# A selective-scan and spiking-neuron kernel: softplus in one ScalarE instruction, its four blocks in one step, the image loop written out

## The chip, the core and the metric

The kernel runs on one core of a Trainium2 chip. Its engines have queues of their own and meet only at semaphores: TensorE (PE) multiplies matrices into PSUM, VectorE (DVE), ScalarE (ACT) and GpSimd (POOL) work on tiles of 128 partitions, SyncE (SP) issues the transfers. The metric is the device time of one execution in microseconds (us), lower is better; the kernel before is given as the median of three runs.

## The reference, cut to what matters

Input x is 8 images of 48 x 48 positions with 256 channels. All is float32.

```python
def block0(x):                       # x: group-normed image, L = 2304 positions
    xh, z = split(x @ W_in)          # 512 inner channels each
    xc = depthwise_conv3x3(xh)
    dt_r, Bp, Cp = split(xc @ W_xproj)            # 8, 16, 16 columns
    dt  = softplus(dt_r @ W_dt + b_dt)            # 512 channels
    dtN = dt @ W_dtN + b_dtN                      # 16 states
    A   = -exp(A_log)                             # 16 numbers
    for t in range(L):                            # h: 512 channels x 16 states
        h = exp(dt[t][:, None] * A) * h + (dtN[t] * Bp[t])[None, :] * xc[t][:, None]
        y[t] = h @ Cp[t] + Dskip * xc[t]
    y = (y - mean(y)) / sqrt(var(y) + 1e-5) * ln_g + ln_b     # over the 512 channels
    return (y * silu(z)) @ W_out + b_out
x = x + block0(group_norm(x))
x = x + lif(group_norm(x) @ W.T + b)              # leaky neuron over the 8 images:
# v = v + (input - v) / 2;  spike = v >= 1;  v = 0 where it spiked
```

## The kernel before

An image is cut into K = 6 tiles of 384 positions (8 rows of 48), and each tile is worked in NS = 16 steps, one for each state n: 8 x 6 x 16 = 768 steps. Channels lie on partitions in four blocks of 128, so a tile for one state is 128 x 1536. In this text "step 9 of tile 0" means s = 9 in tile k = 0, and a step is measured on VectorE, from the start of its first scan part to that of the next step.

Within a step s of a tile in the main stage:

- GpSimd makes the scan's input of state s + 1 (`scan_input`, L599, 128 x 1536), and, past the first tile of an image, adds the carried state into its first column (L606). It may do so as soon as TensorE has transposed the state that last held this third of `st`.
- ScalarE makes the decay of state s + 1 in PSUM (`next_decay`, L741) in two parts, 1024 and 512 columns. There is one `decay` tile, so each part waits until VectorE has scanned the same part of state s. Ahead of that in its queue stands `weigh` (L770) of state s - 1, behind it `save_carry` (L758), and then the step's "late" PSUM evictions.
- VectorE runs the scan (L1054) in two parts, and adds state s - 1 to `y` for two of the tile's three position blocks (L1030), one addition behind each scan part. These additions wait for TensorE's transposes (L1196). For the third block GpSimd adds (L632) what ScalarE weighed, but for the three states in `OWN` (8, 10, 11) VectorE adds it too (L1040), one step later: in steps 9, 11 and 12. In those steps ScalarE has no `weigh`.
- TensorE transposes state s - 1 into `ht` at step s.

Around this, one table, `STEP_GROUPS`, sets in which step the products of the other stages are made, all through two PSUM banks (`work`, NWORK = 2) that are used in turn: the next tile's projection, convolution (`xh`, `cv`), `xp`, `ct`, `dt0` to `dt3`, `dn`; the tile behind's `bt`, `z`, `wo`. The same table orders TensorE's queue and the evictions. A product claims the bank of the product but one before it, and waits until that was evicted; whatever stands behind it in TensorE's queue waits too.

The dt stage of the next tile, before: `dt0`, `dt1` are made in step 7 and `dt2`, `dt3` in step 8. ScalarE evicts each twice (L819 takes relu, L820 the absolute value). In step 9, ahead of its decay, it takes exp and ln(1 + .) of the whole 128 x 1536 tile (`exp_and_log`, L787, L789), and GpSimd adds the two parts (L680), between two scan inputs. `dn`, `first_decay` and the silu of `z` wait for that sum.

The gate: `z0` to `z3` are evicted through silu in steps 10 and 11. Silu is in another activation table than exp, so a table load stands ahead of each pair and another behind it (L726, L931).

Layer norm of the tile behind: sums in step 1, squares in step 2 (L896), the inverse root on GpSimd as a power (L672, L674, then L676), and the normed values on ScalarE in step 3 (L904), which wait for it.

The neuron (`L1_SLOTS`): in tiles 1 to 4 of images 1 to 7 an earlier tile of the image before goes through it in two halves of 128 channels, at steps 1 and 2 or at steps 9 and 10. Each half takes a product `l`, three VectorE operations (charge L995, fire L999, reset L1010) and a copy by ScalarE (L862), and keeps its bank until the reset. Tiles 1, 2 and 3 have a slot at step 9. `TIN`: in tiles 2, 3, 4 the next image's input is transposed (`ti`, steps 6 and 8, ahead of the transposes) and its statistics are taken by VectorE in steps 7 and 9 (L1107).

`walk` writes out the images 0 and 7 and loops over images 1 to 6 with the six tiles as the body; in the loop the semaphore values are register arithmetic.

Of the kernel before, what the change touches and what calls it, by code (L numbers as in the profile page):

```python
# [43 lines left out]
L1_AT = {kc: k for k, taken in L1_SLOTS.items() for kc, _ in taken}  # L44
TO_STEP = {1: 4, 9: 13}
# [24 lines left out]
    7: ([(PRE, "ct")], [(PRE, "dt0"), (PRE, "dt1")], []),  # L70
    8: ([], [(PRE, "dt2"), (PRE, "dt3")], []),
# [97 lines left out]
def vssm_lif_kernel(nc, x, w_in, conv_k, w_xproj, w_dt, b_dt, a_log, dskip, w_dtn, b_dtn, ln_g, ln_b,  # L169
                    w_out, b_out, w1, b1, out):  # L170
    ctx = ExitStack()
    with ctx:
# [65 lines left out]
        ln_rs = sb("ln_rs", [P, NT])  # L238
        ln_nb = sb("ln_nb", [P, NT])
# [126 lines left out]
        def walk(eng, iteration):  # L366
# [1013 lines left out]
```

## Time and profile before

| what | value |
|---|---|
| median of 3 runs | 4500.74 us (4500.32 to 4503.28) |
| the profiled execution | 4504.98 us, of which the span is 4503.0 us |
| busy: DVE, POOL, PE, ACT | 91%, 89%, 80%, 74% |
| mean granted TensorE clock | 0.917 |

The profiled execution is 0.1% above the median. Four engines are busy nearly all the time, and the shares are means over steps with different limits, so the kernel is read step by step: how long each step is on VectorE, which engine works through it, and which wait ends last. The granted clock of TensorE (PEclk) is 1.00 at its upper level of 2.4 GHz and 0.50 at the lower one of 1.2 GHz.

### The profile page before, as it was taken

To read this page: it belongs to the slowest core of one execution; us is meant where nothing else is said; L and a number is where in the kernel's file an instruction comes from. 1 tells how busy PE (TensorE), PEld (TensorE's weight loads), DVE (VectorE), ACT (ScalarE), POOL (GpSimd) and SP (SyncE) were. 2 spreads that over 40 slices of the span, in tenths; PEclk is the share of its full clock that TensorE was granted. 3 is DMA by queue.
4 is the path that set the end of the run, shared out by engine and by line. 5 is a ranking of instruction groups with operands and counts; after the bars stand their busy time and mean duration, and the time that the engine had idled before them with its cause. 6 is when DMAs were issued, how large, how long until landed. Compare 5 with 4: busy or idle time off the path is not lost.

```text
span 4503.0 us, 74479 instructions
## 1 busy us (share of the span) xinstructions
PE 3586.6 (80%) x20244; PEld 2240.9 (50%) x20244; DVE 4078.2 (91%) x4065; ACT 3334.3 (74%) x5686; POOL 4010.6 (89%) x2661
## 2 busy tenths in 40 slices
PE   6788888787887888877878778877878878888876
PEld 3445445554454555555545555545555545445544
DVE  2999999999999999999999999998999999999996
ACT  3777787777777777777777777777777777777774
POOL 3999999889998899988999889998899888999994
PEclk8899999999999989998999989998899998999988
DMA  4223223232233223322232223322232223312310
GB/s 124 69 83 94 79 60 99 85 94 64 78 92 96 78 60 98 91 80 74 76 95 83 78 71 97 87 74 74 71 100 84 74 74 92 98 60 68 109 53 21
DMA packets 189416, 364.40 MB, mean 81 GB/s; under 512 B 27416, under 2 KB 164120, under 8 KB 188960
## 3 DMA queue, kind: packets, MB, share of 16 engines
q1 hardware_dynamic: 188960, 359.12, 27.2%
q8 instruction: 189, 3.10, 0.3%
q14 instruction: 267, 2.19, 0.2%
HBM read 289.84 MB, written 69.21 MB: 80 GB/s over the span
## 4 chain that ended last, share of the span: by engine, by line
POOL 34%; issue 26%; PE 15%; DVE 15%; ACT 7%; DVEq 1%; POOLq 1%; DMA 0%; ACTq 0%; SPq 0%
POOL st L599 28%; DVE st L1054 11%; PE ht L1196 6%; DVE y L1030 2%; POOL y L632 2%; PE work L1267 2%; ACT decay L741 2%; PE work L1233 2%; PE work L1238 1%; PE work L1228 1%; POOL xb L641 1%; POOL st L606 1%; PE work L1274 1%; ACT L931 1%; PE work L1169 1%
## 5 line engine op out<-in xcount | busy, mean ns | idle before, releaser
L1054 DVE TENSOR_TENSOR_SCAN st<-decay,st 128x1024 f32<-128x1024 f32 (+1 forms) x1536 | 2730.3, 1778 | 168.3 <-ACT decay L741 74.8
L599 POOL TENSOR_TENSOR st<-xc,bbc 128x1536 f32<-128x1536 f32 x768 | 2653.5, 3455 | 22.9 <-DMA bbc<-brow 11.0
L741 ACT ACTIVATE decay<-dt,neg_a 128x1024 f32<-128x1024 f32 (+1 forms) x1536 | 1362.0, 900 | 506.8 <-DVE st L1054 504.1
L1196 PE MATMUL ht<-ident,st 128*128 128x128 f32 x9216 | 1372.5, 300 | 444.1 <-DVE st L1054 369.0
L1196 PEld LDWEIGHTS ht<-ident,st 128*128 128x128 f32 x9216 | 1146.4, 154 | 767.9 <-issue 431.9
L1030 DVE SCALAR_TENSOR_TENSOR y<-ht,ct,y 128x512 f32<-128x512 f32 x1536 | 1119.2, 729 | 92.2 <-PE ht L1196 92.0
L632 POOL TENSOR_TENSOR y<-y,weighed 128x512 f32<-128x512 f32 x624 | 794.2, 1273 | 206.5 <-ACT weighed L770 204.0
L770 ACT ACTIVATE weighed<-ht,ct 128x512 f32<-128x512 f32 x624 | 427.0, 684 | 291.2 <-PE ht L1196 289.5
L1169 PE MATMUL work<-tri,conv_w 96*32 96x384 f32 x4608 | 434.8, 512 | 19.1 <-ACT xc L726 13.1
L1233 PE MATMUL work<-xn,win 128*128 128x384 f32 x768 | 343.7, 592 | 130.5 <-DVE volt L1010 100.3
L1228 PE MATMUL work<-xn,win 128*128 128x480 f32 x768 | 355.9, 588 | 4.6 <-ACT xn L873 3.2
L1233 PEld LDWEIGHTS work<-xn,win 128*128 128x128 f32 x768 | 169.7, 236 | 256.7 <-DVE volt L1010 114.9
L1267 PE MATMUL work<-xb,wo 128*128 128x384 f32 x768 | 265.6, 489 | 3.9 <-ACT ot L726 2.1
L1169 PEld LDWEIGHTS work<-tri,conv_w 96*32 96x32 f32 x4608 | 136.3, 113 | 224.1 <-issue 215.7
L680 POOL TENSOR_TENSOR dt<-xb,dt 128x1536 f32<-128x1536 f32 x48 | 165.3, 3443 | 92.5 <-ACT dt L789 92.0
L641 POOL TENSOR_TENSOR xb<-xb,y 128x384 f32<-128x384 f32 x192 | 189.0, 1002 | 31.8 <-ACT xb L726 31.7
L1274 PEld LDWEIGHTS work<-skip_diag,xc 128*128 128x128 f32 x1152 | 148.3, 191 | 102.7 <-DVE img L1089 69.7
L1228 PEld LDWEIGHTS work<-xn,win 128*128 128x128 f32 x768 | 143.0, 200 | 112.9 <-issue 91.9
L1274 PE MATMUL work<-skip_diag,xc 128*128 128x128 f32 x1152 | 155.2, 278 | 38.8 <-DVE img L1089 38.7
L606 POOL TENSOR_TENSOR st<-st,cs 128x4 f32<-128x4 f32 x640 | 134.2, 210 | 55.2 <-POOL st L599 9.7
L1267 PEld LDWEIGHTS work<-xb,wo 128*128 128x128 f32 x768 | 138.4, 190 | 85.7 <-issue 6.2
L1250 PE MATMUL work<-xp,wdt 40*128 40x384 f32 x384 | 163.0, 535 | 4.9 <-ACT dt L820 3.6
(111 smaller groups left out, 3519.7 us busy)
## 6 DMA issues: line engine op xcount, KB each, us to landing
bbc<-brow SPq DMA_DIRECT2D x192, 768.0 KB, 6.1
tri<-rows_of_xh SPq DMA_DIRECT2D x576, 200.0 KB, 3.9
rows_of_xh<-xhp SPq DMA_DIRECT2D x192, 250.0 KB, 2.6
out_dram<-ot SPq DMA_DIRECT2D x43, 384.0 KB, 4.3
xin<-in_x_dram SPq DMA_DIRECT2D x42, 384.0 KB, 3.3
st<-in_x_dram SPq DMA_DIRECT2D x6, 384.0 KB, 5.9
out_dram<-y SPq DMA_DIRECT2D x4, 384.0 KB, 2.5
brow<-xp SPq DMA_DIRECT2D x48, 24.0 KB, 1.5
```

The costliest lines, as they stand in the source:

```text
L599: u = g.tensor_tensor(slot, xc[:, kq % 2, :, :], bbc[:, piece_slot(kq, p), n % PIECE, :].unsqueeze(1).to_broadcast([P, DC, T]), ALU.mult)
L632: g.tensor_tensor(y[:, kq % 2, NTD, :], y[:, kq % 2, NTD, :], weighed[:, n % 2, :], ALU.add).then_inc(s_y2, 1)
L741: a.activation(flat(decay[:, :, :])[:, lo:hi], flat(dt[:, (k + ahead) % 2, :, :])[:, lo:hi], ACT.Exp, scale=neg_a[:, n:n + 1]).then_inc(s_ ...
L770: a.activation(weighed[:, n % 2, :], ht[:, NTD, :], ACT.Copy, scale=ct[:, kq % 2, NTD * NS + n:NTD * NS + n + 1]).then_inc(s_wt, 1)
L1030: v.scalar_tensor_tensor(out=y[:, kq % 2, m, :], in0=ht[:, m, :], scalar=ct[:, kq % 2, m * NS + n:m * NS + n + 1], in1=y[:, kq % 2, m, :], ...
L1054: v.tensor_tensor_scan(state[:, lo:hi], flat(decay[:, :, :])[:, lo:hi], state[:, lo:hi], 0.0 if h == 0 else state[:, lo - 1:lo], ALU.mult, ...
L1169: last = t.matmul(work[g * Q:(g + 1) * Q, i, 0:T].rearrange("p (r w) -> p r w", w=W), conv_w[:, c * NQ + g, dx, :], tri[:, c % 2, g, :, dx ...
L1196: last = t.transpose(ht[:, m, c * P:(c + 1) * P], st[:, j, c, m * P:(m + 1) * P], ident[:, :])
L1228: last = t.matmul(work[:, i, 0:HALO], win[:, h, c * P:(c + 1) * P], xn[:, (kc + 1) % 3, h, :], start=h == 0, stop=h == CH - 1)
L1233: last = t.matmul(work[:, i, 0:T], win[:, h, D + c * P:D + (c + 1) * P], xn[:, xn0, h, W:W + T], start=h == 0, stop=h == CH - 1)
L1267: last = t.matmul(work[:, i, 0:T], wo[:, c, h * P:(h + 1) * P], zs[:, c, :], start=c == 0, stop=c == DC - 1)
L1274: last = t.matmul(work[:, i, c * P:(c + 1) * P], xc[:, par, c, m * P:(m + 1) * P], skip_diag[:, c, :], start=True, stop=True)
```

## The change

Five edits, in the order of the diff:

- `dt0` to `dt3` are all made and evicted in step 8; step 7 has none.
- The neuron slot at step 9 becomes one step: both products and both charges and fires in step 9, the first reset in step 9, the second in step 10 behind the second scan part.
- All eight images are written out; the loop is gone.
- Layer norm: ScalarE makes the negated mean, and the inverse root as ln and exp of three numbers a row; GpSimd keeps only the product L676.
- dt is one ScalarE softplus for each block, straight from PSUM. `exp_and_log` and GpSimd's addition go; `dn`, `first_decay` and the marker column wait for the last eviction instead, and silu no longer waits for dt. A table load stands ahead of the four evictions and one behind them.

```diff
-    7: ([(PRE, "ct")], [(PRE, "dt0"), (PRE, "dt1")], []),
-    8: ([], [(PRE, "dt2"), (PRE, "dt3")], []),
+    7: ([(PRE, "ct")], [], []),
+    8: ([], [(PRE, f"dt{c}") for c in range(4)], []),
...
+def l1_step(a, h):
+
+    return a if a == BOTH_AT else a + h
...
-            for k in range(K):
-                iteration(0, k)
-            with eng.Fori(1, B - 1, 1) as b:
+            for b in range(B):
                 for k in range(K):
                     iteration(b, k)
-            for k in range(K):
-                iteration(B - 1, k)
...
-                        g.tensor_scalar(ln_ve[:, :], ln_ss[:, :], 1.0 / D, LN_EPS, ALU.mult, ALU.add).then_inc(s_lnp, 1)
-                        pool.wait_ge(s_lnp, q0 * 4 + 2)
-                        g.tensor_tensor(ln_rs[:, :], ln_ve[:, :], half_neg[:, 0:NT], ALU.pow).then_inc(s_lnp, 1)
-                        pool.wait_ge(s_lnp, q0 * 4 + 3)
+                        pool.wait_ge(s_lnact, q0 * 5 + 5)
                         g.tensor_tensor(ln_nb[:, :], ln_nm[:, :], ln_rs[:, :], ALU.mult).then_inc(s_lnp, 1)
-                    if s == 9 and PRE in do:
-                        pool.wait_ge(s_ln, b * K + k + 2)
-                        p1 = (k + 1) % 2
-                        g.tensor_tensor(dt[:, p1, :, :], xb[:, :, :], dt[:, p1, :, :], ALU.add).then_inc(s_dt, 1)
...
-                def exp_and_log():
-
-                    await_emptied(act, b, k, f"dt{DC - 1}")
-                    a.activation(dt[:, p1, :, :], dt[:, p1, :, :], ACT.Exp, scale=-1.0).then_inc(s_exp, 1)
-                    act.wait_ge(s_exp, q1 + 1)
-                    a.activation(dt[:, p1, :, :], dt[:, p1, :, :], ACT.Ln, bias=1.0).then_inc(s_ln, 1)
...
-                        a.activation(xb[:, c, :], work[:, i, 0:T], ACT.Relu, bias=bdt[:, c:c + 1])
-                        a.activation(dt[:, p1, c, :], work[:, i, 0:T], ACT.Abs,
+                        a.activation(dt[:, p1, c, :], work[:, i, 0:T], ACT.Softplus,
                                      bias=bdt[:, c:c + 1]).then_inc(emptied[i], 1)
...
+                        a.activation(ln_ve[:, :], ln_ss[:, :], ACT.Ln, scale=1.0 / D, bias=eps[:, :]).then_inc(s_lnact, 1)
+                        act.wait_ge(s_lnact, q0 * 5 + 4)
+                        hold("act", act, b)
+                        a.activation(ln_rs[:, :], ln_ve[:, :], ACT.Exp, scale=-0.5).then_inc(s_lnact, 1)
...
-                    if s in (10, 11) and post:
+                    if s == 8 and pre or s in (10, 11) and post:
                         a.preload_act_table_set(TABLES)
...
+                                if a == BOTH_AT and s == a + 1:
+                                    reset(b, k, kc, 1)
+                                if a == BOTH_AT and s == a:
+                                    charge_and_fire(b, k, kc, 0)
...
+                            if a == BOTH_AT and s == a:
+                                reset(b, k, kc, 0)
+                                charge_and_fire(b, k, kc, 1)
```

ScalarE's queue from step 7 to step 9 of tile 0 of image 0, before (`xb` and `dt` take the two evictions of a block):

```order
L758 ACTIVATE carry<-st 128x4
L819 ACTIVATE xb<-work,bdt 128x384
L820 ACTIVATE dt<-work,bdt 128x384
L819 ACTIVATE xb<-work,bdt 128x384
L820 ACTIVATE dt<-work,bdt 128x384
L787 ACTIVATE dt<-dt 128x1536
L789 ACTIVATE dt<-dt 128x1536
L741 ACTIVATE decay<-dt,neg_a 128x1024
```

The same place after:

```order
L744 ACTIVATE carry<-st 128x4
L799 ACT_TABLE_LOAD
L799 ACTIVATE dt<-work,bdt 128x384 x4
L918 ACT_TABLE_LOAD
L727 ACTIVATE decay<-dt,neg_a 128x1024
```

Between two decays stood two double evictions and the exp and ln; now all four softplus stand there, between two table loads.

TensorE's queue, steps 6 to 12 of the same tile, before (`ht` rows are the transposes, 12 to a step; the rows on `wdt` are the dt products):

```order
L1238 MATMUL work<-xc,wxp 40x384 x4
L1245 MATMUL work<-ident,xp 128x40 x3
L1196 MATMUL ht<-ident,st 128x128 x12
L1250 MATMUL work<-xp,wdt 128x384 x2
L1196 MATMUL ht<-ident,st 128x128 x12
L1250 MATMUL work<-xp,wdt 128x384 x2
L1196 MATMUL ht<-ident,st 128x128 x48
```

After:

```order
L1232 MATMUL work<-xc,wxp 40x384 x4
L1239 MATMUL work<-ident,xp 128x40 x3
L1190 MATMUL ht<-ident,st 128x128 x24
L1244 MATMUL work<-xp,wdt 128x384 x4
L1190 MATMUL ht<-ident,st 128x128 x48
```

The four dt products now follow each other, ahead of the transposes of step 9; with two banks, the third cannot start until the first was evicted.

VectorE's queue in steps 9 and 10 of tile 1 of image 7, which has a neuron slot, before:

```order
L1054 SCALAR_TENSOR_TENSOR st<-decay,st 128x512
L995 SCALAR_TENSOR_TENSOR work<-work,b1s,volt 128x384
L999 SCALAR_TENSOR_TENSOR ob<-work,units,img 128x384
L1030 SCALAR_TENSOR_TENSOR y<-ht,ct,y 128x512
L1040 SCALAR_TENSOR_TENSOR y<-ht,ct,y 128x512
L1010 SCALAR_TENSOR_TENSOR volt<-work,units,volt 128x384
L1054 SCALAR_TENSOR_TENSOR st<-decay,st 128x1024
```

In such a tile after:

```order
L1041 SCALAR_TENSOR_TENSOR st<-decay,st 128x512
L982 SCALAR_TENSOR_TENSOR work<-work,b1s,volt 128x384
L986 SCALAR_TENSOR_TENSOR ob<-work,units,img 128x384
L1017 SCALAR_TENSOR_TENSOR y<-ht,ct,y 128x512
L1027 SCALAR_TENSOR_TENSOR y<-ht,ct,y 128x512
L997 SCALAR_TENSOR_TENSOR volt<-work,units,volt 128x384
L982 SCALAR_TENSOR_TENSOR work<-work,b1s,volt 128x384
L986 SCALAR_TENSOR_TENSOR ob<-work,units,img 128x384
L1041 SCALAR_TENSOR_TENSOR st<-decay,st 128x1024
L1017 SCALAR_TENSOR_TENSOR y<-ht,ct,y 128x512
L1041 SCALAR_TENSOR_TENSOR st<-decay,st 128x512
L997 SCALAR_TENSOR_TENSOR volt<-work,units,volt 128x384
```

The second charge and fire moved up from step 10 to the end of step 9, and the second reset stands ahead of an addition in step 10.

## Rows read from the trace of the kernel before

**Rows 1.** The page, part 1: busy us (share of the span) and instructions.

```profile
PE 3586.6 (80%) x20244; PEld 2240.9 (50%) x20244; DVE 4078.2 (91%) x4065; ACT 3334.3 (74%) x5686; POOL 4010.6 (89%) x2661
```

**Rows 2.** Busy time by stretch: image 7, tile 5, step 10; image 3, tile 0, steps 8 to 10.

```profile
core 0: us, PE busy (x) PEld busy (x) DVE busy (x) ACT busy (x) POOL busy (x), PEclk, DMA share, GB/s
...
4407.56:4412.23 4.67, 4.67 (x17) 3.24 (x17) 4.67 (x5) 2.33 (x3) 4.59 (x4) 0.73 0.01 4
...
1750.96:1755.63 4.67, 3.48 (x17) 1.88 (x15) 4.67 (x5) 4.41 (x9) 4.67 (x3) 0.88 0.00 0
1755.63:1761.88 6.25, 4.40 (x22) 4.00 (x21) 5.42 (x7) 6.19 (x10) 5.05 (x3) 0.50 0.00 0
1761.88:1767.87 5.99, 5.91 (x24) 3.80 (x22) 4.77 (x4) 4.33 (x7) 5.99 (x3) 0.76 0.01 1
```

**Rows 3.** Timeline, image 3, tile 0, step 9: start, us, engine, line, [idle before <-releaser].

```profile
1757.83 0.73 DVE L1030 SCALAR_TENSOR_TENSOR y<-ht,ct,y 128x512 f32<-128x512 f32 x1
...
1759.36 1.48 ACT L789 ACTIVATE dt<-dt 128x1536 f32<-128x1536 f32 x1
...
1760.92 3.44 POOL L680 TENSOR_TENSOR dt<-xb,dt 128x1536 f32<-128x1536 f32 x1 [1.20 <-ACT dt L789]
1761.88 2.29 DVE L1054 TENSOR_TENSOR_SCAN st<-decay,st 128x1024 f32<-128x1024 f32 x1 [0.83 <-ACT decay L741]
...
1767.87 2.29 DVE L1054 TENSOR_TENSOR_SCAN st<-decay,st 128x1024 f32<-128x1024 f32 x1 [1.22 <-POOL st L599]
```

**Rows 4.** Timeline, image 3, tile 4, step 11: transposes at the low clock, a table load.

```profile
2147.13 2.77 PE L1196 MATMUL ht<-ident,st 128*128 128x128 f32 x12
...
2147.88 1.28 ACT L931 ACT_TABLE_LOAD   x1
2148.32 0.75 DVE L1030 SCALAR_TENSOR_TENSOR y<-ht,ct,y 128x512 f32<-128x512 f32 x1 [1.03 <-PE ht L1196]
...
2149.18 1.12 ACT L741 ACTIVATE decay<-dt,neg_a 128x1024 f32<-128x1024 f32 x1
```

**Rows 5.** Timeline, the first tile's dt stage, ahead of the first scan.

```profile
67.95 0.57 ACT L820 ACTIVATE dt<-work,bdt 128x384 f32<-128x384 f32 x1
...
68.57 2.92 PE L1250 MATMUL work<-xp,wdt 40*128 40x384 f32 x4 [0.50 <-ACT dt L820]
...
70.25 0.58 ACT L819 ACTIVATE xb<-work,bdt 128x384 f32<-128x384 f32 x1 [0.79 <-PE work L1250]
...
71.53 0.58 ACT L819 ACTIVATE xb<-work,bdt 128x384 f32<-128x384 f32 x1 [0.23 <-PE work L1250]
...
75.69 3.42 POOL L680 TENSOR_TENSOR dt<-xb,dt 128x1536 f32<-128x1536 f32 x1 [42.62 <-ACT dt L789]
```

**Rows 6.** Busy time by stretch, image 3, tile 2: steps 8, 9, 10, 11.

```profile
1930.77:1937.51 6.74, 5.62 (x25) 4.36 (x26) 4.86 (x6) 4.36 (x9) 3.94 (x3) 0.75 0.19 58
1937.51:1946.86 9.35, 6.50 (x34) 4.04 (x33) 8.03 (x10) 8.25 (x13) 7.58 (x5) 1.00 0.00 1
1946.86:1953.64 6.78, 0.77 (x3) 0.16 (x1) 6.43 (x8) 3.10 (x5) 6.70 (x4) 0.91 0.00 0
1953.64:1960.86 7.22, 7.08 (x22) 5.10 (x23) 5.44 (x6) 5.16 (x8) 4.89 (x5) 0.61 0.00 0
```

**Rows 7.** Stretches: step 15 of tile 5, images 3 and 0; whole tile 1, images 6, 7.

```profile
2252.87:2262.51 9.64, 7.93 (x44) 5.32 (x42) 5.82 (x8) 4.45 (x7) 8.88 (x5) 1.00 0.72 177
604.13:609.91 5.78, 4.32 (x24) 2.91 (x23) 5.75 (x8) 3.34 (x5) 5.78 (x4) 1.00 0.80 199
...
3450.38:3542.36 91.98, 72.92 (x426) 45.52 (x425) 84.72 (x90) 69.23 (x120) 85.72 (x64) 0.94 0.28 82
3997.41:4088.49 91.08, 75.28 (x427) 45.69 (x426) 84.71 (x90) 69.29 (x120) 85.67 (x64) 0.93 0.26 78
```

**Rows 8.** Timelines of ScalarE and VectorE, image 3, tile 5, steps 3 and 4.

```profile
2190.81 2.23 ACT L904 ACTIVATE xb<-y,ln_nb,ln_rs 128x512 f32<-128x512 f32 x3 [1.53 <-POOL ln_nb L676]
...
2194.65 2.29 DVE L1054 TENSOR_TENSOR_SCAN st<-decay,st 128x1024 f32<-128x1024 f32 x1 [1.30 <-ACT decay L741]
```

More of the change, by code:

```diff
@@ L44 @@
 L1_AT = {kc: k for k, taken in L1_SLOTS.items() for kc, _ in taken}
+BOTH_AT = 9
 TO_STEP = {1: 4, 9: 13}
@@ L84, in groups @@
     for kc, a in L1_SLOTS.get(k, ()):
-        if s in (a, a + 1):
-            dve.append((L1, f"l{kc}_{s - a}"))
+        dve += [(L1, f"l{kc}_{h}") for h in range(CH) if s == l1_step(a, h)]
         if s == TO_STEP[a]:
@@ L238, in vssm_lif_kernel @@
         ln_rs = sb("ln_rs", [P, NT])
+        eps = sb("eps", [P, 1])
         ln_nb = sb("ln_nb", [P, NT])
@@ L532, in _ @@
             g.memset(far[:, :], FAR)
+            g.memset(eps[:, :], LN_EPS)
             g.memset(units[:, 0:1], 0.5)
@@ L834, in evacuate @@
                         c = int(name[1:])
-                        if c == 0 and pre:
-                            act.wait_ge(s_dt, q1 + 1)
                         bank_copy(name, zs[:, c, :], T, func=ACT.Silu)
@@ L890, in iteration @@
                                      accum_out=ln_sum[:, NTD:NT]).then_inc(s_lnact, 1)
+                        act.wait_ge(s_lnact, q0 * 5 + 1)
+                        act.wait_ge(s_y, (q0 + 1) * NS * NTD)
+                        need(act, s_lnp, q0)
+                        hold("act", act, b)
+                        a.activation(ln_nm[:, :], ln_sum[:, :], ACT.Copy, scale=-1.0 / D).then_inc(s_lnact, 1)
                     if s == Y_LAG + 1 and post:
-                        act.wait_ge(s_lnp, q0 * 4 + 1)
+                        act.wait_ge(s_lnact, q0 * 5 + 2)
                         hold("act", act, b)
@@ L908, in iteration @@
                             evacuate(name, kind)
-                    if s == 9 and pre:
-                        exp_and_log()
                     if s == 12 and pre and k < K - 1:
@@ L924, in iteration @@
                     for kc, a0_step in (L1_SLOTS.get(k, ()) if L1 in do else ()):
-                        if s in (a0_step, a0_step + 1):
-                            copy_membrane(kc, s - a0_step)
+                        for h in range(CH):
+                            if s == l1_step(a0_step, h):
+                                copy_membrane(kc, h)
                     for kind, name in late:
@@ L1027, in accumulate @@
                 if n == NS - 1:
-                    need(dve, s_lnp, q * 4 - 3)
+                    need(dve, s_lnact, q * 5 - 3)
                     total = ln_sum[:, m:m + 1]
@@ L1099, in iteration @@
                         for kc, a in L1_SLOTS.get(k, ()):
-                            if s in (a, a + 1):
+                            if a == BOTH_AT and s == a:
+                                reset(b, k, kc, 0)
+                                charge_and_fire(b, k, kc, 1)
+                            if a != BOTH_AT and s in (a, a + 1):
                                 reset(b, k, kc, s - a)
@@ L1251, in iteration @@
                         elif name == "dn":
-                            pe.wait_ge(s_dt, q1 + 1)
+                            await_emptied(pe, b, k, f"dt{DC - 1}")
+                            hold("pe", pe, b)
                             for c in range(DC):
```

21 lines of the change are left out of this document (7 added, 14 removed).

## The prediction

> **What bounds the kernel now.** Start with the busy shares [rows 1]: VectorE 91%, GpSimd 89%, so neither alone is the answer. The stretches by step show more. A step in which nothing disturbs VectorE takes 4.67 us, all of it busy [rows 2]; 768 such steps would be 3587 us. The other 916 us are VectorE's own extra work and its waits, and they lie in known steps. In tile 0, step 9 takes 6.25 us and step 10 5.99 us [rows 2], and the timeline names both waits [rows 3]: VectorE stands 0.83 us for the decay, behind ScalarE's exp and ln, and then 1.22 us for the scan input, behind GpSimd's 3.44 us addition. So the dt stage costs some 2.2 us a tile (6.25 + 5.99 against 4.67 twice and 0.67 for VectorE's own third addition). That is the most that removing it can give there.
>
> **Step 9, the term that decides.** It is set by what takes the place of exp and ln. Times count from the step's start, 1755.63. ScalarE's last small copy of step 8 is done at 0.2. Then comes a table load of 1.28, behind which the next instruction starts 0.02 us later [rows 4], so the first softplus runs from 1.5 to 2.1 (0.57, the price of the eviction that it replaces [rows 5]; the trace has no softplus). Only now does the third dt product get its bank. The first tile's dt stage shows this exchange: the bank came free at 68.52, the next block's eviction started at 70.25, the one behind at 71.53 [rows 5]. So 1.73 and 1.28 us, and 0.58 for the last: ScalarE ends dt at 5.7, the table load at 7.0, and the decay is there at 8.1. TensorE meanwhile holds the transposes of state 8 behind the fourth product, which ends at about 5.1. VectorE's first addition waits for them: 1.19 us from the start of slow transposes to the addition (2147.13 to 2148.32) [rows 4] makes it 6.3 instead of 2.2. From that addition to the end of VectorE's work in the step are 3.2 us (1757.83 to 1761.88 less 0.83) [rows 3]. Step 9 becomes 9.5 us where it was 6.25: **TensorE's queue, not ScalarE's, is what is late**. 26 tiles have no neuron slot at step 9; the increase is 3.2 us in tile 0 and up to 4.1 in tile 4, where statistics that were half hidden come on top. I take 3.6 x 26 = **+94 us**.
>
> These prices are at TensorE's lower clock, and this is a choice. The clock already fell to 0.50 in step 9 of tile 0, after steps with 3.5 us of products each [rows 2]. The change takes two products out of step 7 and leaves TensorE idle for about 4 us ahead of the third. The nearest row for such a pause is tile 2, where TensorE did 0.77 us of work in step 10 and had 0.61 in step 11 [rows 6]. The Trainium skill (TensorE: Matmul & The Clock Gate, "What's actually happening") says that the throttled state is the default and activity releases it; by that rule the pause ends slow, and the trace agrees with 0.61.
>
> **Step 10** loses GpSimd's addition: 5.99 goes to 4.67, as in the last tile, which has no dt stage [rows 2]. 1.3 to 1.6 us in most of the 26 tiles, 0.7 in tile 4: **-33 us**.
>
> **Tiles with a neuron slot at step 9** (21). Now steps 9, 10, 11 take 9.35 + 6.78 + 7.22 = 23.35 us in tile 2 [rows 6]. After: 9.5, plus five neuron operations of 0.6 (VectorE's 8.03 us busy in the old step 9 hold three, beside 5.4 as in [rows 2] and the statistics) and 1.0 of statistics, is 13.6; step 10 is 4.67 plus a reset, 5.3; step 11, 4.67 and 0.67 for VectorE's third addition, keeps a part of its wait, since the second gate product still comes slow after a pause (up to the 1.03 of [rows 4]; I take 0.85): 6.2. Together 25.1, +1.8; without statistics +2.2 to +3.0. 2.1 x 21 = **+44 us**.
>
> **Step 8 of tiles 2, 3, 4.** 6.74 us with VectorE busy 4.86 [rows 6]: the input transposes waited for the evictions of `dt0` and `dt1`, and the state's transposes behind them. The evictions are gone from there, so 4.7: -2.0 in 21 tiles, **-42 us**.
>
> **The written-out loop.** Step 15 of tile 5 takes 9.64 us at the jump back and 5.78 in straight code, with the same VectorE work [rows 7]: five jumps, -19 us. Tile 1 is 0.9 us shorter in straight code, with the same VectorE work [rows 7]; tile 0 gains 0.2. For 36 tiles I take -10 us. **-29 us**. The straight images also bound the fear that fetched instructions come late: they have the 4.67 us steps. The Trainium skill (Runtime: NRT & Kernel Launch, "Instruction fetch mechanics") says that prefetch is sequential and a taken branch breaks it; the 3.86 us agree.
>
> **Layer norm.** ScalarE waited 1.53 us for GpSimd's root and VectorE then 1.30 us for the decay [rows 8]. Now two instructions of 0.2 us (with a wait each) stand ahead of the decay in step 2, which costs 0.4, and step 3 is free of its wait; GpSimd is 1.3 us less behind. Net 1.3 in tile 5 (8 times), about as much in tiles 1 to 4 of image 0, 0.5 in tile 0, nothing where the neuron's copies set the start: **-19 us**.
>
> **The first tile.** From the first block's second eviction to the end of GpSimd's addition (67.95 to 79.11) 11.2 us [rows 5] pass, and half a microsecond ahead of it, all ahead of the first scan. Four softplus, the exchange and one load need 5: **-7 us**.
>
> **Sum:** 94 + 44 - 33 - 42 - 29 - 19 - 7 = **+8 us**, on an execution of 4504.98 us (span 4503.0), 4.2 above the median. I put it on the median: 4500.74 + 8 = 4508 or 4509. No difference that can be told; two large halves that cancel. With 0.4 us either way on the 47 step nines its own range is 4488 to 4528.
>
> A price that stands only on a page: the Trainium skill (ScalarE: Activation LUTs, "What ACT_TABLE_LOAD costs") adds a drain of 1.38 us to every load, by which step 9 would be 1.38 longer and the time some 65 us longer. Row 4's 0.02 us behind the load speaks against it, and it has no place in the sum.
>
> **Rivals.**
> - *TensorE stays at the upper clock in step 9.* A dt product then takes 0.77 rather than 1.46 us (the slow row is 2.92 for two [rows 5]), transposes half; step 9 is 7.7, not 9.5. 47 x 1.8, and 12 us from step 11: -97, so 4411; if in half of the tiles, 4460. For it: the clock of tile 2 is 1.00 in step 9 [rows 6]. Against it: there TensorE had no pause. Chance 0.20.
> - *GpSimd's relief reaches further.* Its 4010.6 us [rows 1] are 5.2 a step; less 3.4 and 1.3 us a tile, 4.9, still over the 4.67 of [rows 2]. A lead kept from step 9 on would save that 0.25 us in some 100 steps: 4483. Against it: three thirds of `st` hold no lead of more than two steps. Chance 0.15.
> - *Slower: the clock stays down through steps 10 and 11.* Then the addition waits again as in [rows 4], 1.03 us in the 26 plain tiles: 4535. It decides if the granted clock of steps 10 and 11 is below 0.75, where it was 0.76 and up [rows 2]. Chance 0.16.
> - *The straight code is no gain*, because fetched instructions come late somewhere in eight images: the 29 us are missing, 4537. Chance 0.05.
>
> That the change doesn't do what it says is excluded by the order: one activation per block stands there.
>
> **How the numbers follow.** The likeliest is the sum, chance 0.44. The range reaches from the half-way case of the first rival with margin, 4430, to 4545: outside lie the full fast-clock case and little else. A measurement tells 0.2% (9 us) from no change. Faster: 0.20 of the first rival, 0.12 of the second, 0.05 of the sum's low end, 0.37. Within: 0.21. Slower: 0.21 of the sum, 0.16 and 0.05, 0.42.
>
> **What would show it.** In the changed profile: step 9 of tile 0 at 9.5 us with VectorE waiting about 4 us for transposes and a granted clock near 0.50; step 10 at 4.67; step 8 of tile 2 at 4.7; no 9.6 us step at an image's end; no wait of 1.3 us in step 4 of tile 5. The forecast is wrong if step 9 is under 8.5 us, or if the other steps moved in the sum by more than 25 us.

## The result, and the profile after

The changed kernel takes 4548.85 us (median of 4 runs, 4543.93 to 4549.02), beside 4500.53 us of the kernel before on the same chip. The ratio is 1.0103, with a 95% interval of 1.0086 to 1.0121: slower by 1%, where no difference was forecast (4508 us, range 4430 to 4545). Its profiled execution has a span of 4547.1 us, the one of before 4503.0.

The page of the changed kernel, part 1 (busy us, share of the span, instructions), and two groups of its part 5 (mean ns of one; idle time before, and what ended it):

```profile
PE 3612.4 (79%) x20244; PEld 2263.5 (50%) x20244; DVE 4073.1 (90%) x4065; ACT 3280.3 (72%) x5638; POOL 3787.3 (83%) x2470
...
L599 POOL TENSOR_TENSOR st<-xc,bbc 128x1536 f32<-128x1536 f32 x768 | 2653.1, 3455 | 245.5 <-PE ht L1190 194.5
...
L1017 DVE SCALAR_TENSOR_TENSOR y<-ht,ct,y 128x512 f32<-128x512 f32 x1536 | 1120.9, 730 | 234.9 <-PE ht L1190 234.7
```

Against [rows 1] GpSimd lost 223 us of work and ScalarE 54, and VectorE 5. With 5 us less work in a span 44 us longer, VectorE waited 49 us more. The last row says for what: 234.7 us in front of its additions for TensorE's transposes of the state, where the same group of the page of before has 92.0:

```profile
L1030 DVE SCALAR_TENSOR_TENSOR y<-ht,ct,y 128x512 f32<-128x512 f32 x1536 | 1119.2, 729 | 92.2 <-PE ht L1196 92.0
```

The stretches of image 3 say in which steps (columns: start:end, length, busy us of PE, PEld, DVE, ACT, POOL with instructions, granted clock, DMA share, GB/s). The first four are steps 8, 9, 10 and 12 of tile 0, the next three steps 9, 10 and 11 of tile 1, a tile with a neuron slot, then step 8 of tile 2 and steps 2, 3 and 15 of tile 5:

```profile
1755.72:1760.39 4.67, 2.72 (x14) 1.52 (x12) 4.67 (x5) 2.81 (x5) 4.67 (x3) 1.00 0.00 0
1760.39:1769.81 9.42, 6.84 (x22) 4.75 (x23) 5.45 (x7) 7.03 (x11) 5.07 (x3) 0.50 0.01 2
1769.81:1774.48 4.67, 4.41 (x20) 2.91 (x18) 4.67 (x5) 2.33 (x3) 4.46 (x3) 0.91 0.00 0
1779.81:1786.93 7.12, 5.92 (x32) 3.38 (x31) 5.92 (x7) 7.06 (x14) 6.48 (x5) 1.00 0.02 5
1849.59:1864.06 14.47, 12.03 (x39) 7.71 (x40) 8.39 (x11) 7.30 (x11) 8.35 (x5) 0.66 0.00 1
1864.06:1869.26 5.20, 1.03 (x4) 0.40 (x3) 5.20 (x7) 3.23 (x6) 3.88 (x2) 1.00 0.00 0
1869.26:1874.86 5.60, 5.60 (x22) 4.10 (x21) 5.43 (x6) 5.52 (x8) 4.46 (x5) 0.70 0.00 0
1942.26:1946.92 4.66, 1.85 (x7) 0.73 (x5) 4.66 (x5) 2.92 (x5) 4.58 (x4) 1.00 0.20 70
...
2199.00:2203.95 4.95, 4.09 (x39) 2.10 (x38) 4.75 (x6) 4.89 (x13) 4.54 (x3) 1.00 0.27 76
2203.95:2208.66 4.71, 4.18 (x40) 2.22 (x39) 4.71 (x4) 4.71 (x8) 4.63 (x5) 1.00 0.99 296
...
2268.41:2274.20 5.79, 4.32 (x24) 2.91 (x23) 5.75 (x8) 3.35 (x5) 5.79 (x3) 1.00 0.79 197
```

Step 9 of tile 0 is 9.42 us where [rows 2] had 6.25, and step 10 is 4.67 where it had 5.99. Step 8 of tile 2 fell from 6.74 [rows 6] to 4.66, and step 15 of tile 5 from 9.64 [rows 7] to 5.79. In tile 1 step 9 alone is 14.47 us. VectorE works 8.39 us in it; the other 6 are waits.

Now the timeline of step 9 (start, length, engine, line, operation, [idle time before <-releaser]). Tile 0:

```profile
1756.88 1.55 PE L1244 MATMUL work<-xp,wdt 40*128 40x384 f32 x4
...
1762.01 1.05 ACT L799 ACTIVATE dt<-work,bdt 128x384 f32<-128x384 f32 x2
...
1762.64 2.92 PE L1244 MATMUL work<-xp,wdt 40*128 40x384 f32 x4 [4.20 <-ACT dt L799]
...
1765.50 2.82 PE L1190 MATMUL ht<-ident,st 128*128 128x128 f32 x12
...
1766.20 1.28 ACT L918 ACT_TABLE_LOAD   x1
1766.65 0.75 DVE L1017 SCALAR_TENSOR_TENSOR y<-ht,ct,y 128x512 f32<-128x512 f32 x1 [3.97 <-PE ht L1190]
...
1767.50 1.82 ACT L727 ACTIVATE decay<-dt,neg_a 128x1024 f32<-128x1024 f32 x2
```

TensorE stands 4.20 us for the bank that the first softplus empties. Then it makes the third and fourth product in 2.92 us, where the first two, in step 8 at the upper clock, took 1.55. Only behind them, at 1765.50, come the transposes of state 8, although scan 8 had ended before the step began. VectorE waits 3.97 us for them.

And tile 1, where the neuron's two products stand behind these transposes:

```profile
1854.48 2.82 PE L1190 MATMUL ht<-ident,st 128*128 128x128 f32 x12
...
1855.63 0.75 DVE L1017 SCALAR_TENSOR_TENSOR y<-ht,ct,y 128x512 f32<-128x512 f32 x1 [3.76 <-PE ht L1190]
...
1857.10 3.88 PE L1282 MATMUL work<-img,w1s 128*128 128x384 f32 x8
...
1859.83 0.63 DVE L982 SCALAR_TENSOR_TENSOR work<-work,b1s,volt 128x384 f32<-128x384 f32 x1 [2.25 <-PE work L1282]
```

VectorE waits a second time, 2.25 us for the neuron's first product, and two of its three additions are queued behind that wait. In tile 2 of the same image TensorE's clock was back sooner: over the eight matmuls of the neuron's products the granted clock is 0.94 there and 0.70 in tile 1. They took 2.91 us instead of 3.88, and the second wait was 1.25 us:

```profile
1954.63 2.91 PE L1282 MATMUL work<-img,w1s 128*128 128x384 f32 x8
...
1956.36 0.63 DVE L982 SCALAR_TENSOR_TENSOR work<-work,b1s,volt 128x384 f32<-128x384 f32 x1 [1.25 <-PE work L1282]
```

Over the 21 slot tiles the second wait is 36 us; in the kernel before, VectorE waited 9 us for the neuron's products in step 9.

The two traces, compared step by step over all 48 tiles (us; below zero is shorter):

| where | forecast | measured |
|---|---|---|
| step 9, 26 plain tiles | +94 | +88.4 |
| step 10, the same | -33 | -31.7 |
| steps 9 to 11, 21 slot tiles | +44 | +72.5 |
| step 8, all tiles | -42 | -41.1 |
| step 15 | -19 | -22.3 |
| steps 1 and 2 | -10 | -8.9 |
| step 3 | -19 | -21.1 |
| steps 4, 6 and 7 | 0 | +7.1 |
| step 12 | 0 | +8.0 |
| ahead of the first scan | -7 | -7.8 |
| sum (with the rest, +1) | +8 | +44 |

### The profile page after: what moved, and what is told of

The parts are those of the page before. It is cut to its first block, busy times and chain, and to the rows that moved or that the text cites. A ratio compares the mean times of both kernels' runs of the same rounds, so it can differ in the third digit from the quotient of the medians.

```text
span 4547.1 us, 64002 instructions
## 1 busy us (share of the span) xinstructions
PE 3612.4 (79%) x20244; PEld 2263.5 (50%) x20244; DVE 4073.1 (90%) x4065; ACT 3280.3 (72%) x5638; POOL 3787.3 (83%) x2470
## 3 DMA queue, kind: packets, MB, share of 16 engines
q14 instruction: 169, 1.38, 0.1%
## 4 chain that ended last, share of the span: by engine, by line
DVE 32%; PE 23%; issue 18%; ACT 15%; POOL 12%; DVEq 0%; DMA 0%; POOLq 0%; SPq 0%; ACTq 0%
DVE st L1041 23%; POOL st L599 10%; PE ht L1190 8%; DVE y L1017 4%; PE work L1244 3%; ACT decay L727 2%; PE work L1227 2%; PE work L1262 2%; ACT L918 2%; PE work L1222 1%; PE work L1163 1%; PE work L1232 1%; ACT L799 1%; PE work L1282 1%; ACT xb L878 1%
## 5 line engine op out<-in xcount | busy, mean ns | idle before, releaser
L1190 PE MATMUL ht<-ident,st 128*128 128x128 f32 x9216 | 1395.6, 303 | 323.8 <-DVE st L1041 270.4
L1190 PEld LDWEIGHTS ht<-ident,st 128*128 128x128 f32 x9216 | 1166.3, 156 | 661.8 <-DVE st L1041 429.8
L1017 DVE SCALAR_TENSOR_TENSOR y<-ht,ct,y 128x512 f32<-128x512 f32 x1536 | 1120.9, 730 | 234.9 <-PE ht L1190 234.7
L1227 PE MATMUL work<-xn,win 128*128 128x384 f32 x768 | 313.5, 548 | 144.7 <-DVE volt L997 98.6
L1244 PE MATMUL work<-xp,wdt 40*128 40x384 f32 x384 | 224.6, 724 | 202.9 <-ACT dt L799 201.3
L1227 PEld LDWEIGHTS work<-xn,win 128*128 128x128 f32 x768 | 149.3, 209 | 249.0 <-DVE volt L997 111.5
L1244 PEld LDWEIGHTS work<-xp,wdt 40*128 40x128 f32 x384 | 91.5, 263 | 291.3 <-ACT dt L799 234.5
L1222 PEld LDWEIGHTS work<-xn,win 128*128 128x128 f32 x768 | 143.7, 201 | 113.9 <-issue 92.7
```

The lines of the kernel that those rows point to most:

```text
L1017: v.scalar_tensor_tensor(out=y[:, kq % 2, m, :], in0=ht[:, m, :], scalar=ct[:, kq % 2, m * NS + n:m * NS + n + 1], in1=y[:, kq % 2, m, :], ...
L1190: last = t.transpose(ht[:, m, c * P:(c + 1) * P], st[:, j, c, m * P:(m + 1) * P], ident[:, :])
L1222: last = t.matmul(work[:, i, 0:HALO], win[:, h, c * P:(c + 1) * P], xn[:, (kc + 1) % 3, h, :], start=h == 0, stop=h == CH - 1)
L1227: last = t.matmul(work[:, i, 0:T], win[:, h, D + c * P:D + (c + 1) * P], xn[:, xn0, h, W:W + T], start=h == 0, stop=h == CH - 1)
L1244: last = t.matmul(work[:, i, 0:T], wdt[:, c * P:(c + 1) * P], xp[:, :], start=True, stop=True)
```

## The experiments

Unless something else is said, a number in us is the median of the runs. The kernel before was run beside each set, and had 4501 to 4506 us, so a difference between runs of two sets is good to some 6 us. "Plain" tiles are the 26 without a neuron slot at step 9.

**1. The state's transposes ahead of the third and fourth dt product.** In TensorE's order only:

```diff
                 for s in range(NS):
                     early, dve, late = groups(k, s)
+                    if s == 8:
+                        late = [g for g in late if g[1] not in ("dt2", "dt3")]
+                    if s == 9:
+                        dve = [(PRE, "dt2"), (PRE, "dt3")] + dve
                     for kind, name in early + [("states", "")] + dve + late:
```

> The changed kernel, with one difference: TensorE makes the third and fourth dt product behind the transposes of state 8, not ahead of them. ScalarE's and VectorE's orders are untouched. Theory (TensorE's queue is what is late in step 9): the transposes are done before step 9 begins, VectorE's 4.0 us wait for them goes, and step 9 is then set by ScalarE's decay at 7.7 to 8.3 us (9.4 before this edit): 26 plain tiles x 1.2 = -31 us. In the 21 slot tiles the neuron's products no longer stand behind late transposes, -2 to -4.5 us each, -42 to -95. Together 4430 to 4475 us. Rival (the decay chain over the two banks is the bound and the transposes only wait beside it): the third product comes no earlier, step 9 stays over 9 us, 4535 to 4550 us.

4447.37 us (4440.3 to 4453.2), ratio to before 0.9868 (0.9848 to 0.9887). One change of order on one engine turns a kernel that is 1.0% slower than before into one that is 1.3% faster. Steps 9 of tiles 0 and 1, step 10 of tile 1 and step 4 of tile 3:

```profile
1720.37:1727.66 7.29, 7.22 (x32) 4.74 (x31) 5.42 (x6) 6.22 (x10) 7.07 (x3) 0.79 0.00 0
1808.36:1820.52 12.16, 11.56 (x34) 6.81 (x35) 8.27 (x10) 7.21 (x11) 8.30 (x5) 0.58 0.00 1
1820.52:1825.72 5.20, 1.55 (x6) 0.67 (x5) 5.20 (x6) 3.22 (x6) 3.87 (x2) 1.00 0.00 0
1973.16:1978.37 5.21, 4.23 (x42) 2.61 (x42) 4.87 (x5) 4.19 (x10) 3.74 (x3) 1.00 0.55 153
```

Over all tiles: -55 us in the plain step nines, where -31 was expected, -42 in those with a slot, -18 in step 4. In the slot tiles the wait for the transposes (81 us) is gone, but the wait for the neuron's first product grew from 36 to 78 us, since VectorE comes to it earlier and it still stands behind the two late dt products. In tile 0 the granted clock of step 9 rose from 0.50 to 0.79 with this edit, so a part of the gain there may be the clock's; no run separates the two. The wait moved on to what was expected next. VectorE's scan 10 waits 1.88 us for ScalarE's decay in tile 0:

```profile
1727.66 2.29 DVE L1041 TENSOR_TENSOR_SCAN st<-decay,st 128x1024 f32<-128x1024 f32 x1 [1.88 <-ACT decay L727]
```

**2. TensorE kept busy through its wait**, by making the second dt product six times:

```diff
-                            last = t.matmul(work[:, i, 0:T], wdt[:, c * P:(c + 1) * P], xp[:, :], start=True, stop=True)
+                            for _ in range(6 if name == "dt1" else 1):
+                                last = t.matmul(work[:, i, 0:T], wdt[:, c * P:(c + 1) * P], xp[:, :], start=True,
+                                                stop=True)
```

> The changed kernel, with the second dt product made six times over into the same bank instead of once, so that TensorE works through most of the 4.2 us in which it waits for a bank; the results are the same, and no order changes. Theory (TensorE's lower clock, which follows this pause, prices step 9): the third and fourth products take 0.77 us each rather than 1.46, the transposes 1.7 rather than 2.8, the neuron's products 1.9 rather than 3.9. Step 9 of plain tiles falls from 9.4 to about 7.7 us, of slot tiles from 14.5 to about 11.5: -45 and -60, 4430 to 4460 us. Rival (the clock is down for another reason, or does not answer to this): the granted clock of step 9 stays at 0.50 to 0.66, the repeats take 1.46 us each and delay dt by up to 3 us: 4550 to 4680 us.

4581.7 us (4574.21 to 4593.37), ratio 1.0166: slower, as the rival had it. Step 8 and step 9 of tile 0, and step 9 of tile 5:

```profile
1762.71:1767.38 4.67, 4.67 (x21) 3.01 (x20) 4.67 (x5) 2.81 (x5) 4.67 (x3) 1.00 0.00 0
1767.38:1776.62 9.24, 7.93 (x26) 4.96 (x26) 5.44 (x6) 7.02 (x11) 5.05 (x3) 0.63 0.00 0
2239.08:2252.11 13.03, 12.70 (x34) 7.27 (x32) 5.45 (x5) 6.67 (x8) 6.10 (x4) 0.54 0.00 0
```

In tile 0 the repeats ran at the upper clock and filled TensorE's step 8. The engine then stood only 0.98 us, and yet the clock fell, and the next two products took the low clock's time again:

```profile
1763.87 4.78 PE L1245 MATMUL work<-xp,wdt 40*128 40x384 f32 x14
1769.62 2.76 PE L1245 MATMUL work<-xp,wdt 40*128 40x384 f32 x4 [0.98 <-ACT dt L799]
```

So the low clock of this step came without the 4 us pause too. The repeats are products over 40 rows (`40*128`); whether other work in the pause would have held the upper clock, no run shows. In tile 5 the clock was at 0.50 from step 8 on. There the repeats took twice the time and made step 9 13.03 us instead of 9.06.

**3. Both edits.**

> Both edits: the state's transposes ahead of the third and fourth dt product, and the second product made six times over. If queue order and clock are separate causes of step 9's length, this is faster than either edit alone by 20 us or more: step 9 of plain tiles 7.4 us, bounded by ScalarE's decay, 4400 to 4430 us. If the transposes ahead already fill the pause and so bring the clock back, or leave nothing for the clock to speed up that anybody waits for, it is within 15 us of the run with the order alone. Rival: the repeats now stand ahead of the transposes, and push them back by 3.9 us, so that it is slower than the order alone by 10 to 40 us.

4524.86 us (4511.7 to 4548.3), ratio 1.0052: 77 us slower than edit 1 alone, worse than any of the three expectations. With the repeats in both, the queue order is still worth 57 us (4581.7 to 4524.86), but the extra products eat most of what it gains alone. They stand ahead of the transposes, and step 9 of tile 0 is 10.56 us with TensorE busy for all of it. Over the 26 plain tiles step 9 is 45 us longer than with edit 1 alone; the rest lies ahead of the first scan (10) and in step 4 (15):

```profile
1754.33:1764.89 10.56, 10.56 (x39) 6.78 (x38) 5.52 (x6) 6.33 (x10) 7.11 (x3) 0.70 0.00 0
```

**4. The changed kernel with the neuron slot back in two steps.**

```diff
-BOTH_AT = 9
+BOTH_AT = 99
```

> The changed kernel with the neuron slot of step 9 spread over steps 9 and 10 as it was before the change. Theory (the slot's cost in one step is that its products come at the lower clock behind the late transposes, whatever step the second half stands in): the first neuron product is as late as before this edit, the second half moves to step 10, where the clock is back: the slot tiles' steps 9 to 11 together change by less than 0.5 us of their 25.3, 4540 to 4560 us. Rival (putting both halves in one step is itself the mistake, since VectorE waits for two products instead of one): -1.3 us or more in 21 tiles, 4520 us or less. Third: the second half in step 10 holds up the gate's products and steps 10 and 11 grow, +1 us in 21 tiles, 4570 us.

4567.97 us (4566.06 to 4571.5), ratio 1.0132. The third case: 19 us slower. Tile 1, steps 9 to 11:

```profile
1854.16:1866.36 12.20, 8.48 (x32) 5.74 (x32) 7.23 (x8) 7.29 (x11) 8.35 (x5) 0.72 0.00 1
1866.36:1872.74 6.38, 2.85 (x11) 1.44 (x9) 6.34 (x8) 3.67 (x6) 4.87 (x3) 0.95 0.00 0
1872.74:1879.86 7.12, 6.98 (x21) 4.96 (x22) 5.44 (x6) 5.19 (x8) 3.40 (x3) 0.57 0.00 0
```

25.70 us for the three instead of 25.27, since step 11 is 7.12 instead of 5.60. So the one-step slot is a gain in the changed kernel.

**5 and 6. The kernel before with straight code alone, and with the new layer norm as well.** Experiment 5 takes from the change only

```diff
-            for k in range(K):
-                iteration(0, k)
-            with eng.Fori(1, B - 1, 1) as b:
+            for b in range(B):
                 for k in range(K):
                     iteration(b, k)
-            for k in range(K):
-                iteration(B - 1, k)
```

and experiment 6 also its lines in which ScalarE makes `ln_nm`, `ln_ve` and `ln_rs`.

> The kernel before, with the program written out for all eight images and nothing else changed. Theory: the five jumps back cost 3.8 us each and tile 1 some 0.9 us in the images of the loop: 4500 - 29, 4465 to 4475 us, with step 15 shorter by about 20 us in all. Rival (straight code is no gain because instructions come late somewhere): 4495 to 4505 us.

> The kernel before, written out for all images and with the layer norm's root on ScalarE; dt stage and neuron slot as before. Theory: the layer norm takes 19 us more off than the straight code alone, 4450 us (4445 to 4455), step 3 shorter by 21 us. Rival (the wait at step 3 only moves, to steps 4 and 6, where the changed kernel was 10 us longer than before): 4462 to 4472 us, no difference to the straight code alone that steps 3, 4 and 6 together show.

4466.7 us (4456.63 to 4469.83), ratio 0.991 (0.9888 to 0.9931), and 4450.99 us (4445.21 to 4452.83), 0.9876 (0.9858 to 0.9895). The two harmless parts are worth 38 and 16 us. In the traces straight code takes 23 us off step 15, 14 off steps 1 and 2 and 7 off step 10, and puts 8 on step 8. The layer norm takes 21 off step 3 and puts 6 on step 2, where its two instructions stand ahead of the decay; the spans of the two profiles differ by 15 us. That lies between theory (19) and rival (0), nearer to the theory. Step 15 of tile 5 with straight code, beside 9.64 in [rows 7]:

```profile
2239.45:2245.22 5.77, 4.30 (x24) 2.89 (x23) 5.74 (x8) 3.33 (x5) 5.77 (x4) 1.00 0.79 196
```

**7. The changed kernel with the dt blocks in pairs.**

```diff
-    7: ([(PRE, "ct")], [], []),
-    8: ([], [(PRE, f"dt{c}") for c in range(4)], []),
+    7: ([(PRE, "ct")], [(PRE, "dt0"), (PRE, "dt1")], []),
+    8: ([], [(PRE, "dt2"), (PRE, "dt3")], []),
...
-                    if s == 8 and pre or s in (10, 11) and post:
+                    if s in (7, 8) and pre or s in (10, 11) and post:
```

> The changed kernel, but with the dt blocks evicted in pairs as before the change: the first two at the end of step 7, the other two at the end of step 8, with the two table loads around each pair (four loads a tile in place of two). Theory (putting four blocks into one step is what makes step 9 long, by the exchange of two banks): the exchange is gone, each pair costs ScalarE 3.7 us behind the step's decay, so that the next decay is 2.2 us late: steps 8 and 9 of plain tiles 6.9 us each, 13.8 in place of 14.1; slot tiles gain 2 to 3 us. 4480 to 4515 us, faster than the changed kernel but slower than it with the transposes ahead (4447). Rival (four loads cost more than the exchange): 4550 to 4620 us.

4433.07 us (4427.52 to 4440.02), ratio 0.9835 (0.9815 to 0.9856): 116 us faster than the changed kernel, and 47 us below the low end of my range. Steps 8 and 9 of tile 0, step 9 of tile 1:

```profile
1716.34:1722.23 5.89, 4.69 (x22) 3.15 (x21) 4.75 (x5) 5.83 (x9) 4.60 (x3) 0.80 0.02 4
1722.23:1727.77 5.54, 2.53 (x14) 2.03 (x13) 5.43 (x6) 5.48 (x8) 5.54 (x3) 0.81 0.00 0
1809.12:1819.06 9.94, 8.50 (x29) 5.21 (x28) 8.28 (x11) 6.67 (x10) 7.73 (x5) 0.68 0.00 0
```

I had counted 6.9 us for each step. The decay is in two parts, and the scan's first part needs the first one alone: ScalarE is late by 1.2 us for it, not by 2.2. The slot's step fell by 4.5 us in tile 1 (4.8 in the mean), where I had 2 to 3. There the 3.76 us wait for the transposes is gone, since they are ready when VectorE comes to them. The neuron's products start 2.65 us into the step, where they started at 7.51 (1857.10 above), and VectorE waits less for them:

```profile
1811.77 4.64 PE L1282 MATMUL work<-img,w1s 128*128 128x384 f32 x8 [1.43 <-ACT dt L799]
...
1814.83 0.62 DVE L982 SCALAR_TENSOR_TENSOR work<-work,b1s,volt 128x384 f32<-128x384 f32 x1 [1.59 <-PE work L1282]
```

With this, four blocks in one step is the whole of the change's loss: what remains of it in pairs is faster than before by 1.65%.

**8 and 9. VectorE's additions ahead of the neuron's operations** in the slot's step, with edit 1 and with the pairs:

```diff
-                                if a == BOTH_AT and s == a:
-                                    charge_and_fire(b, k, kc, 0)
...
                             if a == BOTH_AT and s == a:
+                                charge_and_fire(b, k, kc, 0)
+                                charge_and_fire(b, k, kc, 1)
                                 reset(b, k, kc, 0)
-                                charge_and_fire(b, k, kc, 1)
```

> The changed kernel with the transposes ahead of the third and fourth dt product, as in the fastest run so far (4447 us), and one more difference: in the slot's step VectorE does its three additions of state 8 first, and the five neuron operations behind them, and not the first two operations ahead of the additions. Theory (there VectorE stands 3.82 us for the neuron's product with the additions queued behind it, and could have done 1.5 us of them): the slot tiles' step 9 falls from 12.2 to 11.1 us, 21 x 1.1 = -23 us, 4424 us (4418 to 4435). Rival (what ends the step is something else there, ScalarE's copies or its decay): 4440 to 4450 us.

> The changed kernel with the dt blocks in pairs (4433 us so far) and, in the slot's step, VectorE's additions ahead of its five neuron operations. Theory: in tile 1 VectorE stands 1.59 us for the neuron's product with 1.5 us of additions behind it, in tiles 2 and 3 (TensorE's clock at 1.00 there) hardly at all: -5 to -15 us, 4418 to 4430 us, about the fastest run so far (4415) and not clearly below it. Rival: the two gains add in full (-22 as with four blocks in one step), 4405 to 4415 us.

4414.9 us (4411.1 to 4417.81), 0.9796 (0.9779 to 0.9814), and 4415.63 us (4414.71 to 4418.19), 0.9812 (0.9795 to 0.9828). Both gain: 32 us to edit 1 and 17 to the pairs; by the spans of the profiles 22 and 25. Experiment 8 lies 3 us below its theory's range. The pairs' time lies between its theory (4418 to 4430) and its rival (4405 to 4415), and its profile gained what the rival had. Tile 1 with edit 1, steps 9 to 11:

```profile
1808.24:1819.02 10.78, 9.51 (x32) 5.43 (x32) 8.27 (x11) 7.62 (x13) 8.30 (x5) 0.68 0.00 1
1819.02:1824.21 5.19, 2.07 (x6) 1.06 (x7) 5.19 (x6) 2.80 (x6) 4.39 (x2) 1.00 0.00 0
1824.21:1829.55 5.34, 5.34 (x30) 3.78 (x29) 5.34 (x7) 5.28 (x8) 4.16 (x5) 1.00 0.00 0
```

10.78 instead of 12.16 us, and step 11 has no wait left. In tiles 2 and 3 step 9 gained only 0.4 us each: in tile 2 of image 3 the neuron's eight matmuls took 5.49 us, where they took 4.18 with edit 1 alone, and VectorE waited 3.9 us for them in two parts. Of the 21 us in the slot tiles 13 are in step 9 and 8 in step 11.

**10 and 11. Softplus in pairs without the one-step slot, and the slot without softplus.** Both stand on the kernel of experiment 6.

> The changed kernel with the dt blocks in pairs and the neuron slot over two steps as before the change: against the kernel before with straight code and the new layer norm (4451 us) it differs by the softplus alone. Theory (softplus itself is worth little, since what the addition's wait gives back in step 10, the two more table loads take in steps 8 and 9): 4445 to 4460 us. Rival (softplus in pairs is worth all of the 18 us that separate 4433 from 4451, and the one-step slot nothing): 4430 to 4438 us.

> The kernel before with straight code and the new layer norm (4451 us), and with the neuron slot of step 9 in one step; the dt stage is that of before, with exp, ln and GpSimd's addition. Theory (the one-step slot is worth 20 us, as undoing it in the changed kernel cost 19): 4425 to 4438 us. Rival (it was worth that only because the products behind the late transposes are waited for once rather than twice, so that here it gives nothing): 4445 to 4455 us.

4434.87 us (4420.71 to 4452.77), ratio 0.9854 (0.9819 to 0.9888), and 4432.48 us (4427.76 to 4436.87), 0.9844 (0.9828 to 0.9861). The slot alone is worth 18 us, as its theory had it. Softplus alone comes out 16 us better, as its rival had it, with runs so far apart that its theory (4445 to 4460) isn't excluded; the spans differ by 13 us, 3.6 of them ahead of the first scan. Both together (experiment 7) are no better than either; why the two gains don't add isn't shown.

**12. Neither softplus nor grouping: the slot in one step with the additions first, dt by exp and ln.** Experiment 11 with experiment 8's edit of VectorE's order.

> The kernel before with straight code, the new layer norm and the neuron slot in one step (4432 us), and VectorE's additions ahead of the neuron's operations in that step; dt by exp, ln and GpSimd's addition as before the change. Theory (an addition that stands queued behind the wait for the neuron's product costs 1.3 us a slot tile here too, so the two placements of the slot are worth their gain without the softplus): 4408 to 4420 us, the same as the fastest runs with the softplus (4415 and 4416), and the softplus is then worth nothing once the slot is placed well. Rival (step 9 is here bound by the decay behind ln, so the new order gives nothing and the softplus is needed for the rest): 4428 to 4436 us.

4409.85 us (4404.3 to 4416.58), ratio 0.9795 (0.9773 to 0.9817). As the theory had it, and the fastest median here, though not to be told from experiment 8. Steps 9 and 10 of tile 0, and steps 9 and 10 of tile 1:

```profile
1718.17:1724.41 6.24, 4.28 (x21) 3.84 (x20) 5.41 (x6) 6.18 (x10) 4.62 (x3) 0.50 0.00 0
1724.41:1730.39 5.98, 5.98 (x24) 3.98 (x22) 4.77 (x4) 4.32 (x7) 5.98 (x3) 0.69 0.00 0
1805.73:1814.15 8.42, 7.97 (x34) 5.50 (x32) 8.26 (x10) 8.09 (x14) 6.71 (x4) 0.75 0.00 0
1814.15:1819.35 5.20, 2.08 (x6) 1.07 (x7) 5.20 (x7) 2.81 (x6) 5.12 (x4) 1.00 0.00 0
```

Tile 0 keeps the steps of before, 6.24 and 5.98 us, with the waits for ln and for GpSimd's addition. In tile 1 step 9 is 8.42 us with VectorE busy 8.26 of it. The 3.44 us addition stands beside the slot's extra work on VectorE, which has only 0.16 us of wait in the step. So once the slot is placed well, the softplus, which the regrouping serves, has no gain left that these runs can tell: with it, in pairs, the same kernel has 0.9812 (experiment 9), without it 0.9795.

## Why the prediction was wrong

**Step 9 of the plain tiles was right**, in size (+88 for +94) and in cause: TensorE's queue is late, ahead of ScalarE. Experiment 1 takes that order away and gives back 102 us, 55 of them in these steps. The other 33 of the 88 us stay, and there the next bound shows, ScalarE's decay. The exchange of the two banks was read off [rows 5], at the low clock's prices, and it ran at these prices: 2.92 us for two products, as there, with a granted clock of 0.50.

**Steps 10, 8, 15, 3 and the first tile were right** to within 4 us each. In steps 1 and 2 the sum agrees (-8.9 for -10) by luck: experiments 5 and 6 show that the straight code took 14 us off them, and the layer norm's two instructions put 6 on step 2, where the forecast had about 0.4 us a tile inside its layer norm term.

**The step that failed is the slot term, +44 where +72.5 was measured: it left out a wait.** It was made as "9.5, plus five neuron operations of 0.6" and, in tiles 2 and 3, 1.0 of statistics. That sum has VectorE at work without a break from the late transposes on. But the neuron's products stand behind those transposes in the same queue, and no term prices them. The trace shows VectorE waiting a second time, for the first of them: 2.25 us in tile 1, 1.25 in tile 2, 1.65 in tile 3, and 36 us over the 21 tiles. Step 9 is 14.47 us in tile 1 rather than 12.6 (it has no statistics), and 14.6 and 15.0 in tiles 2 and 3 rather than 13.6. Over the 21 tiles the mean excess is 1.3 us, and with steps 10 and 11 the term makes 28 of the 36 missing us. Most of this wait is the price of the place in the queue, not of the clock: with the clock nearly back at its upper level (0.94 over the products, tile 2) it is still 1.25 us, and at 0.70, in tile 1, 1.0 us more.

**Another 15 us are followers that I had not looked for**; terms that came out lower than forecast offset half of them. In the plain tiles step 12 is 7.8 us longer in all. In tile 0 VectorE waits at its end for the decay, which stands behind a table load and other work in ScalarE's queue. The wait is 1.20 us, where it was 0.50. Why ScalarE comes to it later isn't shown.

```profile
1786.93 2.29 DVE L1041 TENSOR_TENSOR_SCAN st<-decay,st 128x1024 f32<-128x1024 f32 x1 [1.20 <-ACT decay L727]
```

The other 7 are in steps 4, 6 and 7. The granted clock of step 4 in tiles 2 to 4 tells two kinds of step apart: at 1.00 it takes 4.7 to 5.2 us, at 0.72 to 0.75 it takes 6.0 to 6.7. Of these 24 steps 20 are of the slow kind in the changed kernel, 11 in the kernel before and 5 in experiment 1. This is step 4 of tile 3 in the changed kernel; the last row of experiment 1 is the same step with 5.21 us at 1.00:

```profile
2017.90:2024.39 6.49, 5.51 (x38) 3.78 (x42) 4.86 (x6) 4.19 (x10) 3.74 (x3) 0.74 0.47 125
```

**The rivals.** The fast clock in step 9 (0.20) did not come. The slower one (0.16) named steps 10 and 11 of plain tiles, and those were free (4.67 us in step 10 of tile 0, at 0.91). The low clock did reach the neuron's products, for their first 2.3 us in tile 1, but inside the slot tiles' step 9, a place that the rival did not name. Its 4535 was nearer than 4508. The straight code was no loss but a gain of 38 us, more than the 29 forecast.

All the signs that the prediction named for itself came true, from the 9.5 us step 9 of tile 0 to the 4.7 us step 8 of tile 2, but none of them looks at a slot tile.

**What the forecast also left out** is to ask what else could stand in the queue. It saw that transposes which could have run were behind products which could not, priced that, and took the four blocks in one step as given. The runs priced the other groupings: in pairs, two more table loads cost step 8 1.2 us in tile 0, and step 9 is 3.9 us shorter.

## What to carry to other kernels

When work is grouped to save table loads, count the buffers that it goes through: four blocks over two banks make the producer wait for the consumer, and everything queued behind the producer on its engine waits too. Put what is ready ahead of what must wait for a bank (here one change of order, -102 us), and put an engine's free work ahead of its waits in the same way (here -17 to -32 us). Before a stall is removed by a new instruction, look whether other work can stand beside it: here that was worth as much as the instruction.

When a term makes a queue late, go on down that queue and ask who waits for each thing behind: here a second consumer stood there, and its wait was the missing term. When a term prices one group of instructions at the low clock, price what follows in the same queue at it too, until a row shows the recovery.

## What the runs showed of the hardware

- In step 9 of tile 0 TensorE's lower clock came both behind a pause of 4.20 us (granted clock 0.50) and, in experiment 2, behind repeats at the upper clock and a pause of 0.98 us (0.63 over the step): the four matmuls behind took 2.92 and 2.76 us, where 1.55 us is the price at the upper clock. The repeats are products over 40 rows, and no other work was put in the pause. What decides where a low stretch falls isn't settled by these runs. That it moves with small shifts of the work is seen in step 4 of tiles 2 to 4: 6.5 us at 0.74 in the changed kernel, 5.2 us at 1.00 with experiment 1, some 18 us over a run.
- A softplus of 128x384 from PSUM took 0.58 us, the same as the abs and relu that it replaces [rows 5]. In the timelines here the next instruction starts about 0.02 us behind a table load of 1.28 us (1766.20 + 1.28, and the decay at 1767.50). The Trainium skill (ScalarE: Activation LUTs, "What ACT_TABLE_LOAD costs") adds a drain of 1.38 us to every load; no such gap is seen here. In experiment 7 ScalarE is busy 5.83 of the 5.89 us of step 8, with two loads in it, which leaves no room for two such drains, 2.76 us.
